# First expert feed-forward of a vision tower: up matrices stand in TensorE 32 columns at a time, tokens run through

### Which function is being tuned?

```python
last = hidden_states[:, -1, :]
logits = gelu(last @ Wp1 + bp1) @ Wp2 + bp2
sel = argmax(softmax(logits))                      # one expert of 8 for each image
h = gelu(einsum('bsh,bhf->bsf', hidden_states, W1[sel]) + b1[sel])   # 256 -> 512
reasoned = einsum('bsf,bfh->bsh', h, W2[sel]) + b2[sel]              # 512 -> 256
return hidden_states + 0.3 * (reasoned @ Wo + bo)
```

### What does the change do?

The up product is turned around: 32 columns of an up matrix stand in TensorE and the 36 tokens of its image run through, 64 products for each pair, with features on partitions in the result. Gelu therefore writes the down product's operand itself, and the transposes and VectorE's copy of them fall away. Both images' up matrices are now copied, one by VectorE and the other by ScalarE, since the stationary operand is taken from a copy; the first two pairs' down matrices move from ScalarE to VectorE. The two PSUM banks of the transposes serve as a third bank for the up results and a second for the down results. The pick of the second half uses tanh, which needs no change of table, with a few more small VectorE operations in place of the exponential. The order of the pairs' parts on TensorE is written out, and the two halves' pieces of statistics, the residual's VectorE operations and the last table load stand at other places of it.

```diff
 ON_ACT = PAIRS - 2
+COLUMNS = 32
+UP_SETS = 3
+W2_DVE = 2
 HEADS, HD = 16, 16
 CHH = 128 // HD
...
+        def up_second(p):
+            return q[:, :, 0:FFN] if p % 2 else kqv[:, :, 0:FFN]
...
+            second_expert = {}
+            def second_matrix(p):
+                act.wait_ge(S["pick_ready"], p // HPAIRS + 1)
+                if p >= 2:
+                    act.wait_ge(S["f1_mm"], p - 1)
+                r = (2 * p + 1) % 8
+                second_expert[p] = act.value_load(pick[r:r + 1, p // HPAIRS, 0:1], min_val=0, max_val=EXP - 1)
+                act.activation(up_second(p), w1a[:, bass.ds(second_expert[p], 1), :, :], ACT.Copy)\
+                   .then_inc(S["w1_second"], 1)
             act.wait_ge(S["w1a_in"], 16)
-            e = act.value_load(pick[1:2, 0, 0:1], min_val=0, max_val=EXP - 1)
-            act.activation(w1s[:, 0, 1, :], w1a[:, bass.ds(e, 1), 1, :], ACT.Copy).then_inc(S["w1_second"], 1)
+            act.wait_ge(S["score_mm"], PAIRS)
+            second_matrix(0)
             square(1, 1)
             one_hot_columns(0)
+            second_matrix(1)
...
+            def down_matrix(p):
+                act.wait_ge(S["f2_mm"], p - 1)
+                act.activation(w2s[:, p % 2, :, :], w2a[:, bass.ds(second_expert[p], 1), :, :], ACT.Copy)\
+                   .then_inc(S["w2_copied"], 1)
...
+            def hidden_gelu(p):
+                act.wait_ge(S["f1_mm"], p + 1)
...
+                src = ps[:, p % UP_SETS, 0:FC * 2 * SEQ].rearrange("p (k i s) -> p (k i) s", k=FC, i=2)
+                dst = hgT[:, p % 2, :, :].rearrange("p k (i s) -> p (k i) s", i=2)
+                act.activation(dst[:, :, 0:SEQ], src, ACT.Gelu).then_inc(S["f1_gelu"], 1)
...
+            for p in range(PAIRS + 1):
                 if p < PAIRS:
-                    act.wait_ge(S["f1_mm"], p + 1)
-                    if p >= 2:
-                        act.wait_ge(S["f1_t"], p - 1)
-                    act.activation(hg[:, p % 2, :], ps[:, p % 2, :], ACT.Gelu).then_inc(S["f1_gelu"], 1)
+                    hidden_gelu(p)
+                if W2_DVE <= p < PAIRS:
+                    down_matrix(p)
+                if p == 0:
+                    predictor_gelu(1)
+                if p >= 1:
+                    rows_out(p - 1)
                 if p == 1:
-                    predictor_gelu(1)
-                if 1 <= p <= PAIRS:
-                    second_matrix(p - 1)
+                    predictor_tanh(1)
                 if p == 2:
-                    act.preload_act_table_set("natural_log_exp_and_others")
-                    predictor_exp(1)
-                    act.preload_act_table_set("gelu_and_others")
+                    one_hot_columns(1)
+                if p + 2 < PAIRS:
+                    second_matrix(p + 2)
                 if p == 3:
-                    one_hot_columns(1)
+                    act.wait_ge(S["pad_ready"], 1)
+                    with nc.allow_non_contiguous_dma(reason="one number a row"):
+                        act.dma_start(xd.rearrange("(b p) f -> p b f", p=TILE)[:, :, EMB], pad_id[:, :].bitcast(F32))\
+                           .then_inc(S["prefilled"], 16)
                 if p == PAIRS - 1:
                     act.preload_act_table_set("natural_log_exp_and_others")
-                if p == PAIRS + 1:
                     square(2, 0)
...
                 dve.wait_ge(S["p2_exp"], t + 1)
+                if t == 1:
+                    dve.tensor_scalar(lg[:, t, :], ex8[:, t, :], -1.0, 1.0, ALU.mult, ALU.add)
+                    link(dve.tensor_scalar(pr8[:, t, :], ex8[:, t, :], 1.0, None, ALU.add))
+                    link(dve.reciprocal(lg[:, t, :], lg[:, t, :]))
+                    link(dve.tensor_tensor(ex8[:, t, :], pr8[:, t, :], lg[:, t, :], ALU.mult))
+                    link(dve.tensor_reduce(sm8[:, t:t + 1], ex8[:, t, :], AX.X, ALU.add))
                 link(dve.reciprocal(rs8[:, t:t + 1], sm8[:, t:t + 1]))
                 link(dve.tensor_scalar(pr8[:, t, :], ex8[:, t, :], rs8[:, t:t + 1], None, ALU.mult))
...
                 if p >= 2:
                     dve.wait_ge(S["f1_mm"], p - 1)
+                r = 2 * p % 8
+                e = dve.value_load(pick[r:r + 1, p // HPAIRS, 0:1], min_val=0, max_val=EXP - 1)
+                dve.tensor_copy(w1s[:, p % 2, :, :], w1a[:, bass.ds(e, 1), :, :]).then_inc(S["w1_copied"], 1)
+            def down_matrix(p):
                 r = (2 * p + 1) % 8
-                e = dve.value_load(pick[r:r + 1, p // HPAIRS, 0:1], min_val=0, max_val=EXP - 1)
-                part = slice(0, 1 if p == 0 else CH)
-                dve.tensor_copy(w1s[:, p % 2, part, :], w1a[:, bass.ds(e, 1), part, :]).then_inc(S["w1_copied"], 1)
+                e = dve.value_load(pick[r:r + 1, 0, 0:1], min_val=0, max_val=EXP - 1)
+                dve.tensor_copy(w2s[:, p % 2, :, :], w2a[:, bass.ds(e, 1), :, :]).then_inc(S["w2_first"], 1)
+            one_hot(0)
             first_matrix(0)
-            one_hot(0)
             centre(1, 1, h)
-            for p in range(PAIRS + 4):
-                if p == 3:
-                    predictor_pick(1)
-                    one_hot(1)
-                if p + 1 < PAIRS:
-                    first_matrix(p + 1)
+            first_matrix(1)
+            dve.wait_ge(S["w2a_in"], 32)
+            down_matrix(0)
+            scale(1, 1, xn)
+            first_matrix(2)
+            down_matrix(1)
+            dve.wait_ge(S["bias_ready"], 1)
+            residual(0)
+            first_matrix(3)
+            predictor_logits(1)
+            predictor_pick(1)
+            one_hot(1)
+            def reasoned_rows(p):
+                dve.wait_ge(S["f2_t"], p + 1)
+                src = ps[:, 5, 0:2 * 128].rearrange("p (c i s) -> p c i s", c=CH, i=2)
+                dst = rT[:, :, 2 * p * SEQ:2 * (p + 1) * SEQ].rearrange("p c (i s) -> p c i s", i=2)
+                for c in range(CH):
+                    last = dve.tensor_copy(dst[:, c], src[:, c, :, 0:SEQ])
+                last.then_inc(S["r_ready"], 1)
+            for p in range(PAIRS):
+                reasoned_rows(p)
+                if p < HPAIRS:
+                    first_matrix(HPAIRS + p)
                 if p == 0:
...
+                    residual(1)
+                if p == HPAIRS - 1:
                     add_ffn(0)
-                if p == PAIRS:
+                if p == HPAIRS:
                     centre(2, 0, h)
             def slots(t):
             mean(1, 1, h)
             keep_busy(5, 4)
-            first_expert = {}
-            def load_expert(p):
+            chosen_expert = {}
+            def load_experts(p):
                 pe.wait_ge(S["pick_ready"], p // HPAIRS + 1)
-                r = 2 * p % 8
-                first_expert[p] = pe.value_load(pick[r:r + 1, p // HPAIRS, 0:1], min_val=0, max_val=EXP - 1)
-            def up_weights(p, i, k):
-                return w1s[:, p % 2, k, :] if i else w1a[:, bass.ds(first_expert[p], 1), k, :]
+                for i in range(1):
+                    r = (2 * p + i) % 8
+                    chosen_expert[p, i] = pe.value_load(pick[r:r + 1, p // HPAIRS, 0:1], min_val=0, max_val=EXP - 1)
             def down_weights(p, i, k):
...
+                return w2s[:, p % 2, k, :] if i else w2a[:, bass.ds(chosen_expert[p, 0], 1), k, :]
+            def features_up(p):
+                if p >= UP_SETS:
+                    pe.wait_ge(S["f1_gelu"], p - UP_SETS + 1)
+                for i in range(2):
+                    pe.wait_ge(S["w1_second" if i else "w1_copied"], p + 1)
+                    w = up_second(p) if i else w1s[:, p % 2, :, :]
+                    toks = slice((2 * p + i) * SEQ, (2 * p + i + 1) * SEQ)
+                    for k in range(FC):
+                        o = 2 * SEQ * k + SEQ * i
+                        for c in range(CH):
+                            for at in range(0, 128, COLUMNS):
+                                pe.matmul(ps[at:at + COLUMNS, p % UP_SETS, o:o + SEQ],
+                                          w[:, c, 128 * k + at:128 * k + at + COLUMNS], xn[:, c, toks],
+                                          start=(i == 0 and k == 0 and c == 0), stop=False)
                 if p == 0:
                     pe.wait_ge(S["bias_ready"], 1)
                 pe.wait_ge(S["hot_columns"], p // HPAIRS + 1)
+                for k in range(FC):
+                    o = 2 * SEQ * k
+                    last = pe.matmul(ps[:, p % UP_SETS, o:o + 2 * SEQ], bias_parts[:, 128 * k:128 * k + 128],
+                                     hotT[:, 2 * p:2 * p + 2, 0:SEQ], start=False, stop=(k == FC - 1))
+                last.then_inc(S["f1_mm"], 1)
+            def rows_down(p):
+                load_experts(p)
+                pe.wait_ge(S["f1_gelu"], p + 1)
+                if p == 0:
+                    pe.wait_ge(S["w2a_in"], 32)
+                if p < W2_DVE:
+                    pe.wait_ge(S["w2_first"], p + 1)
+                else:
```

(165 more changed lines are left out.)

### What does the profiler show before the change?

One profiled execution on the slowest core, in us unless ns is written; L12 is line 12 of the kernel. 1 busy time (PEld: TensorE's weight loads), 2 busy tenths in 40 slices (PEclk: granted clock), 3 DMA queues, 4 the chain that ended last, 5 costly groups with the idle time before them and its releaser, 6 DMA issues.

```text
span 313.3 us, 6605 instructions
## 1 busy us (share of the span) xinstructions
PE 285.1 (91%) x2341; PEld 229.6 (73%) x2341; DVE 201.2 (64%) x464; ACT 160.4 (51%) x314; POOL 123.2 (39%) x125
## 2 busy tenths in 40 slices
PE   8989999999998999979897999899987999999990
PEld 5968876773434455756566988899986999999890
DVE  0656776464587323989985797669485877644336
ACT  2646757565553453344515584656754675444400
POOL 7096575322892002000000069966796053223220
PEclk9999999999999999999999999999999999999997
DMA  7999300009999972800003000084228622211144
GB/s 234 411 439 429 144 3 3 2 8 325 291 159 180 178 108 71 355 6 0 0 3 142 2 0 2 0 319 168 81 66 284 230 67 85 88 50 37 41 141 130
DMA packets 24031, 41.39 MB, mean 132 GB/s; under 512 B 8032, under 2 KB 17864, under 8 KB 23488
## 3 DMA queue, kind: packets, MB, share of 16 engines
q1 hardware_dynamic: 15328, 34.11, 35.3%
q10 hardware_dynamic: 7024, 3.37, 5.7%
q0 software_dynamic: 1648, 3.50, 3.4%
HBM read 30.78 MB, written 10.19 MB: 131 GB/s over the span
## 4 chain that ended last, share of the span: by engine, by line
PE 68%; DVE 16%; ACT 8%; issue 5%; DMA 1%; DVEq 1%; ACTq 1%; SPq 0%
PE ps L1681 11%; PE ps L1683 10%; PE ps L1682 10%; PE ps L1661 4%; PE ps L1667 3%; PE ps L1883 3%; PE ps L1914 3%; PE ps L1756 3%; PE ps L1675 3%; PE ps L1770 3%; PE ps L1734 2%; PE ps L2280 2%; DVE acc L1646 2%; DMA X<-patches 1%; PE ps L1657 1%
## 5 line engine op out<-in xcount | busy, mean ns | idle before, releaser
L651 POOL TENSOR_TENSOR wslot<-wraw,wslot 128x352 fp32r<-128x352 f32 (+1 forms) x34 | 34.2, 1007 | 2.5
L693 POOL DMA_INDIRECT yd<-yrow,xrow x16 | 17.8, 1111 | 42.0 <-ACT yrow L1039 42.0
L667 POOL CAST rows<-cst 96x6 uint32<-96x6 f32 x2 | 0.3, 190 | 58.3 <-DVE xlo L1092 58.3
L898 ACT ACTIVATE wslot<-wraw 128x1408 fp32r<-128x1408 f32 (+1 forms) x19 | 21.2, 1121 | 1.9 <-issue 1.9
L1681 PE MATMUL ps<-wslot,xT_hi 128*128 x64 | 21.9, 343 | 0.0
L1683 PE MATMUL ps<-wslot,xT_hi 128*128 x64 | 20.6, 323 | 0.0
L1682 PE MATMUL ps<-wslot,xT_lo 128*128 x64 | 20.6, 323 | 0.0
L1883 PE MATMUL ps<-w1a,xn 128*64 x32 | 16.0, 607 | 0.5 <-issue 0.4
L1613 DVE TENSOR_TENSOR hp<-sil_t,ps 128x352 f32<-128x352 f32 x16 | 8.3, 520 | 12.4 <-PE ps L1683 8.6
L1883 PE MATMUL ps<-w1s,xn 128*64 128x512 f32 x32 | 15.6, 605 | 0.6 <-DVE w1s L1233 0.6
L707 ACT ACTIVATE sq<-xc 128x576 f32<-128x576 f32 x10 | 6.8, 682 | 17.7 <-DVE xc L1070 17.7
(11 more groups left out here) (295 smaller groups left out, 941.4 us busy)
## 6 DMA issues: line engine op xcount, KB each, us to landing
xd<-pad SPq DMA_DIRECT2D x1, 6144.0 KB, 43.7
wraw<-moe_gu SPq DMA_DIRECT2D x7, 704.0 KB, 6.0
w1a<-w1x SPq DMA_DIRECT2D x1, 4096.0 KB, 17.6
w2a<-w2x SPq DMA_DIRECT2D x1, 4096.0 KB, 25.4
wraw<-moe_down SPq DMA_DIRECT2D x6, 384.0 KB, 6.4
wraw<-moe_gu ACTq DMA_DIRECT2D x3, 704.0 KB, 4.5
xrow<-xd SPq DMA_DIRECT2D x16, 128.5 KB, 2.1
fw<-ffn_w SPq DMA_DIRECT2D x2, 1024.0 KB, 9.0
```

Source lines behind the costliest of these rows:

```text
L651: pool.tensor_tensor(lo[:, piece], raw[:, piece], hi[:, piece].bitcast(F32), ALU.subtract)\
L693: pool.indirect_dma_start(yd, bass.IndirectOffsetOnAxis(xrow[t % ROW_SLOTS][:, EMB:EMB + 1].bitcast(U32), 0), yrow[:, t % 2, :], None).the ...
L898: act.activation(hi, raw, ACT.Copy).then_inc(S["w_hi"], 1)
```

### How fast was the old version?

| | |
|---|---|
| time, median of 3 executions | 316.14 us (314.90 to 316.56) |
| the profiled execution | 315.15 us, span 313.3 us |
| granted TensorE clock, mean | 0.995 |
| TensorE matmul busy | 285.1 us, 91% |
| VectorE / ScalarE / GpSimd busy | 201.2 / 160.4 / 123.2 us |
| chain that ended last, by engine | PE 68%, DVE 16%, ACT 8%, issue 5% |
| the first feed-forward's pairs in the chain | 71.4 to 124.4 us |

### Did it help?

The kernel now needs 3.8% more time.

The changed kernel is slower: 328.62 us median (327.72 to 329.42) against 316.35 us for the kernel before, ratio 1.038 (95% interval 1.032 to 1.045). All of it lies in the first feed-forward. From the first up product to the second half's output projection it took 53.0 us before (71.4 to 124.4) and takes 65.3 us now (71.4 to 136.7).

The account below looks back on a forecast made before the run. TensorE alone was taken to bound 98.6 to 124.4 us, and TensorE alternating with VectorE and ScalarE 71.4 to 98.6 us. 3.8 - 2.0 + 2.3 = 4.1 us less gave 312.0 us, range 307 to 318.

Parts of the forecast that it names:

- The failed step: Up product in the first feed-forward: 128 records at the pace of the attention's value products, an estimated 1.6 us, against 1.87.
- The counter-case of the prediction: Up products: pace fails over 128 records in a row, 2.5 us each, 7.2 us over eight pairs, 319 us; slower: 0.18.
- Down and bias products stay about as they are: Down and bias products of the first feed-forward: about unchanged in time, so no term in the sum.
- The variance ahead of the last down product: Next layer's variance, late stretch: TensorE waits for ScalarE's table load and square, 1.28 + 0.68, about 2.0 us lost.
- the late stretch: 98.6 to 124.4 us, TensorE alone: three up products and five groups of transposes save 3.8 us, before the variance's wait.
- the early stretch: 71.4 to 98.6 us, TensorE alternating with VectorE and ScalarE: products and transposes give 3.1 us, 2.3 credited after VectorE's added copies.

### Why was the prediction wrong?

It forecast 312.0 us, 4.1 less than before; measured were 328.62 us, 12.3 more. The main cause: the turned-around up product needs four times as many TensorE instructions (1245 products' records in the stage, 300 before), and they arrive late beside the 9.8 MB that are transferred in the same stretch. TensorE stands still for 11.3 us in waits for nothing that the profile shows (0.4 us before), and after those waits the granted clock is at half (1.2 GHz) for much of 77 to 106 us.

- **That it needs both the instructions and the transfers is shown.** With a quarter of the up products (128 columns standing), beside the same transfers, no such wait is left. With all the products but without the transfers, 2.8 us of them are left and none above 0.8. With the transfers but without GpSimd's work, 13.5 us, and the stage stays at 65.6 us. The stage took 53.0 us before and 65.3 after; without transfers 49.7 and 50.8.
- **That the waits are for instructions is shown by where they fall.** They begin in the middle of an up product, one of them between two bias products, where no semaphore is. Counting all of TensorE's instructions, exactly 256 lie between one of the four long waits and the next, and with GpSimd's work held back the waits fall at the same four instructions. A 16 KB packet of the instruction queue stands for 256 instructions: in the whole program there are 27 packets for its 7053 TensorE instructions, in the kernel before 20 for 5183. In the stage the changed kernel fetches ten (0.16 MB) where the kernel before fetched three. The Trainium skill, "Runtime: NRT & Kernel Launch", section "Instruction fetch mechanics", says that the sequencer fetches 16 KiB blocks of 256 instructions through a DMA queue of its own and that the cost of a boundary is mostly hidden. Size and count agree with the trace; hidden it is without the transfers (0.8 us at most), but beside the transfers a boundary cost 2.1 to 3.3 us.
- **The transfers delay the start of the packet.** For the four long waits the packet started 4.1, 3.6, 6.0 and 5.2 us after TensorE had begun the 256 instructions before; for the same four without the transfers 0.7, 1.1, 1.5 and 0.8 us. The packet itself takes about 1.2 us in both, and TensorE went on 1.2 to 1.6 us after its end. In the kernel before, beside the same transfers, packets started as much as 7.5 and 8.4 us late, but there 256 instructions last 17 to 21 us, and TensorE waited 0.4 us in all. The request for a packet is not in the trace, so where it is held up stays open.
- **The failed step** is the one that priced an up product at 128 records of the attention's pace, 1.6 us, and took TensorE to have its instructions at hand. The pace itself was even better, 1.24 us at full clock. The counter-case of the prediction, that the pace breaks over 128 records in a row, had the right place and the wrong form: not slower records but a halt at each block of instructions.
- **The prediction's "Down and bias products stay about as they are" failed with it.** At half clock the down product took 3.61, 3.35 and 3.61 us instead of 1.88, which is 4.9 us more; four up products lost 2.7 us the same way.
- **The sizes that were right.** The up products and the transposes give an estimated 8 x (1.87 - 1.24) + 8 x 0.59 = 9.8 us back. The variance ahead of the last down product makes TensorE wait 2.5 us; 2.0 were forecast. Put together as an estimate: 10.9 more of such waits, 7.6 for the clock and 2.5 for the variance, less 9.8, is 11.2 of the 12.3 us measured. One count was off: the sum gave the late stretch five groups of transposes and the early one three, and the trace of the kernel before has four in each. Counted so, the late stretch saves 3.2 us instead of 3.8, and the sum is 3.5 instead of 4.1; the forecast did not fail by it.
- **The gain did not come without the transfers either.** There the stage is 50.8 us against 49.7 for the kernel before, in a single execution of each; the 4.1 us less that were forecast do not show. The trace of the changed kernel still has 2.8 us of waits for nothing visible, the 2.5 us before the variance, and a clock that fell twice after TensorE had stood still, so that the first down product took 3.42 us; the kernel before kept a full clock in that stretch. Whether the 2.3 us that the forecast credited to the early stretch were ever there, no run shows.

### What carries over to other kernels?

Count instructions when a product is cut into small ones: time per product read from 16 of them in a row (32 records) says nothing of several hundred, whose instructions have to be fetched beside whatever else is transferred. Before choosing the shape, look at the instruction queue's packets in the stretch and compare two times: how long 256 TensorE instructions last (17 to 21 us in the kernel before, about 4 us in the changed kernel without the transfers), and how long the next packet takes, which started 3.5 to 8.4 us late beside the transfers of the two kernels and needed another 2.4 to 2.8 us until TensorE went on. Where the first was the shorter, TensorE halted. Moving a large transfer that nobody awaits out of the stage gave back 4 us by the ratios here and 5.7 by the medians (328.62 to 322.92).

### What did the runs show of the hardware?

- 64 products of 32 standing and 36 moving columns, each in two passes, took 1.24 us at full clock: 19 ns a product, 10 ns a record. With 128 standing columns a record took 115 ns, so the 128 records of 32 columns were done in a third of the time of 32 records of 128 (1.24 against 3.69 us).
- One 16384-byte packet of the instruction queue came for every 256 TensorE instructions (27 for 7053). In the feed-forward each started only after TensorE had begun the 256 before: at most 2.0 us after while no large transfer ran, 2.1 to 8.4 us after in the early part of the stage, while weights and padding were moved.
- The granted clock fell to half during or after most waits of 2 to 3 us (at 76, 93 and 100 us in the changed kernel, but not after the 2.5 us at 129). In the kernel with 128 columns standing it also fell while TensorE's records showed no gap: busy 4.00 of 4.00 us in each of the four windows from 70 to 86 us, at a clock of 1.00, 1.00, 0.70 and 0.50. Before that fall it had loaded 128 columns for every 36 that moved. So records without a gap did not keep the clock there; why, no run here shows.
